# Query and key projections in three rounded products, and a reordered change from attention to the second feed-forward block

**Profiler page.** The page is one execution under the profiler, slowest core; times in us unless marked ns, Lnnn a source line. Parts: engine busy times, 40 slices in busy tenths (PEclk is TensorE's granted clock), DMA queues, the critical chain, the costliest instruction groups (busy, mean ns, idle before and its releaser), DMA issues. The chain is left out here.

```text
span 3033.4 us, 58777 instructions
## 1 busy us (share of the span) xinstructions
PE 2758.7 (91%) x19042; PEld 1661.2 (55%) x19170; DVE 2044.5 (67%) x4302; ACT 2013.4 (66%) x5058; POOL 1265.0 (42%) x1274
## 2 busy tenths in 40 slices
PE   6998999899889899988989889999899988999898
PEld 4673444466666444456766544445666654444665
DVE  6776666577676666657677666656767766664875
ACT  4775666678677566666767656657767765665775
POOL 3332545534432355553343134555335314455433
PEclk8998999999999999999999999999999999999999
DMA  2000111000000111100000011100000001110000
GB/s 89 26 2 21 38 37 35 2 2 2 9 26 1 28 33 34 35 2 1 1 9 26 1 37 37 37 19 2 1 1 28 7 3 38 37 37 18 1 1 8
DMA packets 41279, 58.31 MB, mean 19 GB/s; under 512 B 9168, under 2 KB 30288, under 8 KB 40784
## 3 DMA queue, kind: packets, MB, share of 16 engines
q1 hardware_dynamic: 41040, 55.21, 6.0%
HBM read 53.09 MB, written 2.10 MB: 18 GB/s over the span
## 5 line engine op out<-in xcount | busy, mean ns | idle before, releaser
L1100 ACT ACTIVATE aprobs<-psum,acol 128x512 f32<-128x512 f32 (+3 forms) x768 | 405.7, 578 | 390.7 <-PE psum L666 305.7
L339 POOL TENSOR_TENSOR acc<-acc,aprobs 128x512 f32<-128x512 f32 (+3 forms) x512 | 449.7, 901 | 303.1 <-ACT aprobs L1100 303.1
L277 POOL TENSOR_TENSOR rot<-rot,tsin 128x512 f32<-128x512 f32 x260 | 332.6, 1282 | 562.1 <-DVE tsin L1309 561.8
L1518 DVE CUSTOM_DVE_ANT_0 lsq<-psum,arow 128x512 f32<-128x512 f32 (+3 forms) x768 | 397.1, 554 | 238.1 <-PE psum L637 130.0
L996 ACT ACTIVATE psum<-psum,negm 128x128 f32<-128x128 f32 x1024 | 355.7, 360 | 64.4 <-DVE negm L1320 58.3
L286 POOL TENSOR_TENSOR rot<-rot,rn 128x512 f32<-128x512 f32 x260 | 268.4, 1053 | 273.4 <-ACT rn L981 273.4
L661 PE MATMUL psum<-aqq,akk 128*128 128x512 f32 (+3 forms) x768 | 323.2, 421 | 10.3 <-ACT aprobs L1100 5.5
L682 PE MATMUL psum<-aprobs,v 128*64 128x512 f32 (+3 forms) x1536 | 331.2, 511 | 0.0
L479 PE MATMUL psum<-pt,vw 64*128 64x128 f32 x2048 | 285.4, 285 | 26.5 <-ACT pt L1001 26.5
L479 PEld LDWEIGHTS psum<-pt,vw 64*128 64x128 f32 x2048 | 247.0, 189 | 70.0 <-issue 40.2
L663 PE MATMUL psum<-aqm,akl 96*128 96x512 f32 (+3 forms) x768 | 269.5, 351 | 0.0
(11 more groups left out here) (161 smaller groups left out, 6076.4 us busy)
## 6 DMA issues: line engine op xcount, KB each, us to landing
arow<-a_rows SPq DMA_DIRECT2D x64, 512.0 KB, 4.7
awq<-a_proj SPq DMA_DIRECT2D x64, 64.5 KB, 1.9
xn<-xt SPq DMA_DIRECT2D x5, 512.0 KB, 3.4
tab<-tables SPq DMA_DIRECT2D x2, 1024.0 KB, 8.7
awv<-a_val SPq DMA_DIRECT2D x32, 64.0 KB, 3.8
abv<-a_bv SPq DMA_DIRECT2D x32, 64.0 KB, 3.8
awo<-a_out SPq DMA_DIRECT2D x32, 64.0 KB, 1.8
out<-x SPq DMA_DIRECT2D x4, 512.0 KB, 3.2
```

The source lines that it names most:

```text
L277: nc.gpsimd.tensor_tensor(r, r, tsin[:, i, :], ALU.add).then_inc((addq_done, addk_done)[i], 1)
L339: nc.gpsimd.tensor_tensor(to, to, new, ALU.add).then_inc(acc_done[j], 1)
L1100: fn(aprobs[:, c % 3, j, 0:qn], psum[:, 4 + j, 0:qn], ACT.Exp, bias=acol[:, q, j, kb:kb + 1], scale=D ** -0.5).then_inc(ap_done[j], 1)
L1518: last = nc.vector.tensor_tensor_reduce(junk[:, j, 0:kn], psum[:, bank + j, 0:kn], arow[:, j, k:k + kn], 1.0, -3e38, ALU.add, ALU.max, acc ...
```

**Starting point.**

| what | value |
|---|---|
| time, median of three runs | 3033.51 us (3032.29 to 3037.62) |
| the profiled execution | 3035.25 us, span 3033.4 us |
| PE busy | 2758.7 us (91%) |
| PE weight loads | 1661.2 us (55%) |
| DVE busy | 2044.5 us (67%) |
| ACT busy | 2013.4 us (66%) |
| POOL busy | 1265.0 us (42%) |
| mean granted PE clock | 0.98 |

**Task.**

```python
x = L0_attn_X                                    # (4, 1024, 128), fp32
x = x + 0.5 * ffn(layernorm(x))                  # two layers of windowed attention (window 64) and a gated MLP
x = x + attn(layernorm(x))                       # 16 heads of 64, causal, distance bias; all in fp32
x = x + 0.5 * ffn(layernorm(x))                  # the same two layers and weights again
# attn: qkv = X @ W_qkv + b; softmax(Q K^T / 8 + alibi) V; @ W_out + b_out
```

**Change tried.** Attention: the projections of pairs 1 to 7 are made of three fp32r products; ACT rounds `h` and the weights, POOL takes the rests. Pair 0 keeps its fp32 products.

```diff
                 def project(g, q, j, b, bank, free=None, first=False):
...
+                    if first:
...
+                        return
+                    pe.wait_ge(ahl_done, s * 2 + b + 1)
                     if b == 0:
-                        pe.wait_ge(awq_in[j], g * 16 + 16)
-                    mm(psum[:, bank, :], awq[j][:, 0:P], h[:, half(b)], start=True, stop=True).then_inc(aqk_done, 1)
+                        pe.wait_ge(awl_done, g * 2 + j + 1)
+                    mm(psum[:, bank, :], awqh[j][:, :], hh[:, half(b)], start=True, stop=False)
+                    mm(psum[:, bank, :], awqh[j][:, :], hl[:, half(b)], start=False, stop=False)
+                    mm(psum[:, bank, :], awql[j][:, :], hh[:, half(b)], start=False, stop=True).then_inc(aqk_done, 1)
...
+                def rounded_attention(b):                                        # ACT, once a sequence and half
+                    fn(hh[:, half(b)], h[:, half(b)], ACT.Copy).then_inc(ahh_done, 1)
+                def rounded_weights(g, first=False):                             # ACT, end of pair g - 2
+                    for j in range(2):
+                        fn(awqh[j][:, :], awq[j][:, 0:P], ACT.Copy).then_inc(awh_done, 3 if first and j == 0 else 1)
...
+                def weight_rest(g, first=False):                                 # POOL, after the pair's additions
+                    for j in range(2):
+                        pool.wait_ge(awh_done, g * 2 + j + 1)
+                        nc.gpsimd.tensor_tensor(awql[j][:, :], awq[j][:, 0:P], awqh[j][:, :].bitcast(F32),
+                                                ALU.subtract).then_inc(awl_done, 3 if first and j == 0 else 1)
```

```diff
                     queries_keys(0)
                     output(it, 1, 3, (ln_done, (s * LNS + 2 + LAYERS) * 2 + 1))
-                    leaving_centre(1)
                     fresh_centre(s)
                     queries_keys(1)
+                    leaving_centre(1)
+                    fresh_variance(0)
                     leaving_variance(1)
-                    fresh_variance()
+                    turned(0)
+                    fresh_variance(1)
+                    queries_keys(2)
                     pe.wait_ge(ln_done, (s * LNS + 2 + LAYERS) * 2 + 2)
-                    turned(0)
-                    queries_keys(2)
```

```diff
-                    if c == NB:
-                        gelu(0)
                     if c:
                         turned(c - 1, 0)
                         turned(c - 1, 1)
+                    if c == NB:
+                        gelu(0)
...
-                    if fresh and c in (NB - 2, NB - 1):
-                        for i in ((0, 1), (2,))[c - NB + 2]:
-                            later[0](i, z)
...
+                if fresh:
+                    act.wait_ge(z_done, fresh_count + 2)
+                    for i in range(3):
+                        later[0](i, z)
```

More of the change, by code:

```diff
@@ L41 @@
 SQ_FLOOR = 2.0 ** -63
-LNS = 3 + 2 * LAYERS
+LNS = 2 + 2 * LAYERS
 RING = 4
@@ L124, in program @@
             aqm = [[fs(f"aqm{q}{j}", [AUG, T], F32R) for j in range(2)] for q in range(2)]
+            awqh, awql = ([fs(f"{n}{j}", [P, P], F32R) for j in range(2)] for n in ("awqh", "awql"))
         consts_in, x_in, x_ready = map(sem, ("consts_in", "x_in", "x_ready"))
@@ L312, in fresh_y, with fresh_z @@
                     product(y[:, half(b)], z[:, half(b)], ones[:, :]).then_inc(y_set, 1)
+            def fresh_z(s):
+                for b in range(2):
+                    pool.wait_ge(zrstd_done, s * 2 + b + 1)
+                    product(z[:, half(b)], z[:, half(b)], rstd[:, b, :]).then_inc(z_done, 1)
             def fresh_x(s):
@@ L320, in attn, with rest_of_h, pair @@
             def attn(s):
-                def pair(it):
+                def weight_rest(g, first=False):
[3 more added lines that the diff above has]
+                                                ALU.subtract).then_inc(awl_done, 3 if first and j == 0 else 1)
+                def rest_of_h(b):
+                    pool.wait_ge(ahh_done, s * 2 + b + 1)
+                    nc.gpsimd.tensor_tensor(hl[:, half(b)], h[:, half(b)], hh[:, half(b)].bitcast(F32),
+                                            ALU.subtract).then_inc(ahl_done, 1)
+                def pair(it, first=False, last=False):
+                    if first:
+                        rest_of_h(0)
                     for c in range(NCH):
                         b, kb, q0 = CHUNKS[c]
+                        if first and c == 4:
+                            rest_of_h(1)
+                            weight_rest(it + 1, True)
                         if kb == 0:
@@ L339, in pair @@
                                 nc.gpsimd.tensor_tensor(to, to, new, ALU.add).then_inc(acc_done[j], 1)
-                with pool.Fori(0, APAIRS) as p:
-                    pair(s * APAIRS + p)
+                    if not last:
+                        weight_rest(it + 2)
+                pair(s * APAIRS, first=True)
+                with pool.Fori(0, APAIRS - 3) as p:
+                    pair(s * APAIRS + p + 1)
+                pair(s * APAIRS + (APAIRS - 2), last=True)
+                pair(s * APAIRS + (APAIRS - 1), last=True)
             pool.wait_ge(ones_set, 2)
@@ L352, in _ @@
                 attn(s)
-                for l in range(LAYERS):
-                    layer(s * (2 * LAYERS) + LAYERS + l)
+                layer(s * (2 * LAYERS) + LAYERS, range(2))
+                fresh_z(s)
+                layer(s * (2 * LAYERS) + LAYERS, range(2, NB))
+                layer(s * (2 * LAYERS) + LAYERS + 1)
+                pool.wait_ge(z_done, s * 2 + 2)
                 rest_h(s * (2 * LAYERS) + 2 * LAYERS)
@@ L374, in fresh_centre @@
                 for b in range(2):
-                    mm(psum[:, 6 + b, :], centre[:, :], xn[:, half(b)], start=True, stop=True).then_inc(cen_done, 1)
+                    mm(psum[:, 6 + b, :], centre[:, :], xn[:, half(b)], start=True, stop=True).then_inc(zcen_done, 1)
             def prepared(l):
@@ L603, in attn, with project @@
             def attn(s):
-                def project(g, q, j, b, bank, free=None):
+                def project(g, q, j, b, bank, free=None, first=False):
                     if free is not None:
                         pe.wait_ge(*free)
+                    if first:
+                        if b == 0:
+                            pe.wait_ge(awq_in[j], g * 16 + 16)
+                        mm(psum[:, bank, :], awq[j][:, 0:P], h[:, half(b)], start=True, stop=True).then_inc(aqk_done, 1)
+                        return
+                    pe.wait_ge(ahl_done, s * 2 + b + 1)
                     if b == 0:
-                        pe.wait_ge(awq_in[j], g * 16 + 16)
-                    mm(psum[:, bank, :], awq[j][:, 0:P], h[:, half(b)], start=True, stop=True).then_inc(aqk_done, 1)
+                        pe.wait_ge(awl_done, g * 2 + j + 1)
+                    mm(psum[:, bank, :], awqh[j][:, :], hh[:, half(b)], start=True, stop=False)
+                    mm(psum[:, bank, :], awqh[j][:, :], hl[:, half(b)], start=False, stop=False)
+                    mm(psum[:, bank, :], awql[j][:, :], hh[:, half(b)], start=False, stop=True).then_inc(aqk_done, 1)
                 def values(g, b, bank, free=None):
@@ L705, in leaving_centre @@
                     pe.wait_ge(att_done, (s + 1) * (2 * APAIRS) + b - 1)
-                    if b == 0:
-                        pe.wait_ge(arc_done, (s + 1) * (2 * APAIRS) - 1)
-                    mm(psum[:, (1, 3)[b], :], centre[:, :], x[:, half(b)], start=True, stop=True).then_inc(cen_done, 1)
+                    mm(psum[:, (1, 4)[b], :], centre[:, :], x[:, half(b)], start=True, stop=True).then_inc(cen_done, 1)
                 def leaving_variance(b):
                     pe.wait_ge(lsq_done, (s * LNS + 2 + LAYERS) * 2 + b + 1)
-                    mm(psum[:, (3, 2)[b], :], meanw[:, :], lsq[:, b, :], start=True, stop=True).then_inc(var_done, 1)
+                    mm(psum[:, (3, 5)[b], :], meanw[:, :], lsq[:, b, :], start=True, stop=True).then_inc(var_done, 1)
                 def pair(it, q, last=False):
@@ L733, in service @@
                             project(g, 1 - q, 1, 1, 0, (alo_done, g * 4 + 3))
-                        if c == (6 if last else 7):
+                        if c == 5 and last:
+                            summed(it, 0, 0, (arc_done, it * 2))
+                        if c == 7 and not last:
                             summed(it, 0, 1, (att_done, it * 2))
+                        if c == 7 and last:
+                            output(it, 0, 2, (amax_done, it * NR + NR))
                         if c == 8 and last:
-                            output(it, 0, 2, (amax_done, it * NR + NR))
+                            leaving_centre(0)
                         if c == 9 and last:
-                            leaving_centre(0)
-                        if c == 10 and last:
                             leaving_variance(0)
```

(87 more changed lines are left out.)

28 lines of the change are left out of this document (17 added, 11 removed).

**Outcome.** Change in run time: -2.3%.

The changed kernel took 2966.06 us (median of four runs, 2960.26 to 2969.08) against 3035.02 us before: a ratio of 0.9771 with a 95% interval from 0.9753 to 0.9789, 69 us less. The forecast was 2985 us with a range of 2958 to 3014.

A forecast was written before the change was run, and what follows sets the result against it. PE was taken to set the pace inside attention pairs, chains through ACT and DVE after attention and at the phase's end. 21 - 3 + 20 + 10 = 48 us less gave 2985 us, range 2958 to 3014 us.

The forecast's parts named there:

- the sum (48 us): Whole kernel: 21 us net in the attention pairs, less 3 for rounding h, plus 20 after attention and 10 at the phase's end.
- Projections: Attention pairs: three-part products instead of fp32 remove 29 us from PE's path, less 8 us of stall, net 21 us.
- 3 us at the entry: Where a sequence enters attention: rounding h costs ACT an estimated 3 us in all.
- The saving: Each attention projection: 0.95 us falls to three spacings of 0.23 us, 0.69 us; 0.26 us less, four times a pair, 28 pairs.
- The stall of 0.29 us a pair: Next pair's first projection: PE waits for weight rounding and rests, 0.75 us against 0.46 us of score products; 8 us in all.
- After attention: Behind attention: earlier first-half norm and second-half work filling waits return half of 10 us lost, 5 us in each of four sequences.
- End of the layers: Last layer of the phase: rounding z no longer precedes copies PE waits for; 2.5 of 9.7 us back, 10 us in all.
- The clock: After attention and at the phase's end: granted clock of 0.94 and 0.83, counted in the 10 and 9.7 us lost there.
- The strongest way to slower: Attention pairs: roundings and rests in series on the path, 42 us against 29 gained, new orders bring nothing: 3047 us; slower 0.04.

**Why the forecast held, and where its steps failed.**

The forecast of a faster kernel was right and the time of 2966 us lies in its range, but the sum (48 us) was 21 us too small, and its terms were right to different degrees. The main cause is time in which PE waited for chains of ACT and DVE and no longer does, at two places. With the new order on ACT at the end of the layers alone the kernel took 3008.11 us for 3029.62, 21.5 us less; with the new hand-over after attention as well, and one fp32 product for each projection, 2987.20 us, 20.9 us less again. The three-part projections came third: with them the kernel took 2969.55 us, still with the rounding of z in the loop, 17.6 us less. Four to thirteen runs stand behind each of these times, and each differs by several us from run to run.

Where no clock dip stands, the traces give some 18 us for the order on ACT, 20 for the hand-over and 10 for the projections. That these make 48 us again is chance, as the forecast made it of other terms; the other 21 us of the 69 lie beside them, and the granted clock is the nearest account of these.

- **Projections: net 21 us less 3 us at the entry was forecast; the traces show 10 us.** The saving was over-sized, 0.26 us each: I had counted the 0.95 us from an fp32 product to the next against three bare spacings of 0.23 us. But the step from a projection to the product behind it is 0.09 us longer than a spacing in both forms (0.52 for 0.43 us behind the fp32 one, 0.32 for 0.23 behind the last of the three). So it is 0.79 us, and 0.16 us is saved (0.08 to 0.17 in the four places of a pair). The stall of 0.29 us a pair that I set against it did not come: PE began the projection 0.04 us after the mask before it, since it has nearly 1 us of scores and masks to make while ACT (0.31 us) and POOL (0.46 us) prepare the first weights; I had counted two score products, 0.46 us. The two errors partly cancel: 38.60 to 38.14 us a pair, 9.1 us in the twenty steady periods, and 0.2 us a sequence in the stretch behind them (71.6 us with fp32 projections, 71.4 with the split). For the 3 us at the entry no run gives a size: from the sixth gelu of the layer ahead to the first added output it is 79.4 us before and 79.2 after in the mean of four, but single ones lie between 78.0 and 81.4. The Trainium skill, "FP8 and Floating Point Precision", section TensorE Precision Notes, counts four passes for a true fp32 product; the 0.86 us of its two spacings against 0.23 us for one of the short products, 3.7 times, comes near that.
- **After attention: 20 us was forecast; the traces show about 23, some 20 of them free of clock.** PE's idle time was the right thing to read. Its waits there of 1.95, 0.84 and 1.19 us shrank to 0.33 and 0.59. The stretch from the sixth pair's first added output to the next layer's first maximum fell from 78.3 to 71.4 us in the mean of four sequences, and the layer behind it takes 1.2 us longer, a net of 5.7 us each. With the projections as one product it is 71.6 us, so this does not depend on the split.
- **End of the layers: 10 us was forecast, in the last layer of each sequence; 18 came free of clock, as half of the cause was left out.** I named the rounding of z. It did stand in the chain: PE's gap ahead of the weighted products was 2.5 us in the four layers with the rounding and 1.37 in the twelve without, and the loop before it 1.1 us longer, together 2.2 us each or 9 us. What I left out is the first gelu with its table load (1.28 + 0.69 us), which stood ahead of the copies in all sixteen layers: behind them, the gap is 0.78 us everywhere, 0.59 us less in each, 9.4 us. The two act in series: with the rounding put back into the loop, and the copies still ahead of the gelu, PE's wait stayed closed (12.84 us behind the last maxima) and only the 1.1 us a sequence came back. The rounding moved alone was not run, so its share of the gap is read from the layers without it. 21.5 us were measured with this order alone. The Trainium skill, "ScalarE: Activation LUTs", section What ACT_TABLE_LOAD costs, gives 1283 ns for the load and 1380 ns more for a drain; the load agrees, but here the gelu starts 0.02 us after the load, and the load right behind the rounding, so no drain is seen at this place.
- **The clock was in the sum only as a part of the idle figures.** Missing clock went from 52.9 to 35.1 us between the two traces, 17.8 us, beside about 48 us of shorter stretches, which comes near the 69 us. In the trace of the kernel before, three of four last layers took 18.4 to 18.6 us behind the last maxima, with products at 1.2 GHz, and one took 14.55. Two products that nobody reads, put into PE's gap, took these three dips away (14.55 us in all four), yet the time stayed (3028.80 for 3029.62 us), with dips at other places. So the dips at this place go with the long gap, but how many a run has is not fixed by one gap, and how much of the 69 us the change owes to the clock stays open. The Trainium skill, "TensorE: Matmul & The Clock Gate", section The HAM clock gate, calls the slow state the default that activity releases, and the point of release dependent on the run. The times fit the second: the same kernel before had mean granted clocks from 0.978 to 0.984 and times from 3024.79 to 3038.67 us.

The strongest way to slower that was named, both roundings and both rests of a pair's weights on PE's path, did not come, as the stall did not: the weights were ready while PE made its scores.

**What to carry to other kernels.**

Read what stands ahead of the wait in the engine's own order: an activation that needs a table load (1.28 us here) should stand behind any copy that the busiest engine waits for, also in layers where no long wait shows. When a product is split into cheaper ones, count from its start to the start of the next product of another kind, and not in bare spacings. A clock dip of 4 us at one place is no gain to count on: here it went when the gap was filled, and the time stayed.

**What was unexpected in the hardware.**

- The weighted product behind a projection starts 0.09 us later than the bare spacing of the projection's own products: 0.32 for 0.23 us behind the three-part form, 0.52 for 0.43 us behind the fp32 one. As it stands in both, a switch of type does not explain it; what does was not tested.
- Behind a gap of 2.5 us followed by small products the granted clock fell in three of four cases to the lower level (fp32 products at 2.07 us for 1.02). Behind gaps of 1.37 us at the same point of other layers one stretch in 24 was longer (kernel before, and the one with the gap filled), and behind gaps of 0.8 us none of 68. But the time with the long gap filled was the same.
- The same kernel's time moved by 14 us (3024.79 to 3038.67) with its mean granted clock between 0.984 and 0.978, so a difference of up to 0.46% between two single runs of such a kernel says nothing.
